# Decay rows by broadcast DMA and a GpSimd mask in place of four TensorE passes per pair of heads

### Which function is being tuned?

```python
xn = _layernorm(x, axis=-1)
zxbcdt = xn @ in_proj_w.T                   # z (8192), x (8192), B, C (1024 each), dt (128 heads)
xBC = _silu(causal_conv4(xBC))
dt = softplus(dt + dt_bias);  xs = x * dt;  Adt = -exp(A_log) * dt
A_cumsum = cumsum(Adt within a chunk)
L = exp(A_cumsum[i] - A_cumsum[j]) for j <= i, else 0
Y_diag = ((C_i . B_j) * L) @ xs             # inside a chunk
Y_off = C @ states_before_the_chunk * exp(A_cumsum)
y = (Y_diag + Y_off + D * x) * silu(z)
y = group_rms_norm(y) * norm_w
out = x + y @ out_proj_w.T + (xn @ dequantised_ffn_w.T + bias)
```

### What does the change do?

The cumulative sum is stored whole in DRAM. For each pair one DMA reads its two rows and writes them to all 128 partitions of one of two `em` buffers (1 MB in SBUF). GpSimd puts -1e30 above the diagonal with one affine_select over 128 x 2048, ScalarE takes exp in place. The spreads, the selection matrix and the split of the sum into two parts are gone. z is projected in one piece, before the product with the states. VectorE takes the first scores ahead of the first taps and the second scores ahead of the second taps, and writes its sum straight into `ys`; the buffer `ysum` is gone.

```diff
-            sp.wait_ge(dt_step, 19)
-            sp.dma_start(acs_d[0], wo_hi[:, 4 * HID:6 * HID].bitcast(F32)).then_inc(scratch_out, 16)
-            sp.dma_start(acs_d[1], wo_lo[:, 4 * HID:6 * HID].bitcast(F32)).then_inc(scratch_out, 16)
+            sp.wait_ge(dt_step, 16)
+            sp.dma_start(acs_d, em[1][:, 1, :]).then_inc(scratch_out, 16)
+
+            def load_rows(slot, q):
+
+                sp.dma_start(em[slot][:, :, :], acs_d[bass.ds(q * 2, 2), :].unsqueeze(0).to_broadcast([P, 2, SEQ])).then_inc(rows_in, 16)
 
...
             sp.dma_start(vec_d, tt).then_inc(scratch_out, 16)
+
+            sp.wait_ge(scratch_out, 48)
+            load_rows(0, 0)
...
-                        sp.wait_ge(row_spread, START + q * 4)
-                        for part in range(2):
-                            sp.dma_start(acs_row[MR + 2 * part:MR + 2 * part + 2, :].bitcast(F32),
-                                         acs_d[part][bass.ds(q * 2, 2), :]).then_inc(row_in, 16)
+                        sp.wait_ge(ydiag, START + q)
+                        load_rows((par + 1) % 2, (q + 1) % PAIRS)
...
+            def mask_rows(slot):
+
+                rows = em[slot][:, :, :].rearrange("p h (c i) -> p (h c) i", i=CH)
+                eng.affine_select(out=rows, in_=rows, compare_op=ALU.is_ge, fill=FAR, base=0,
+                                  pattern=[[0, 2 * NCH], [1, CH]], channel_multiplier=-1).then_inc(rows_masked, 1)
+
+            pool.wait_ge(rows_in, 16)
+            mask_rows(0)
             with pool.Fori(0, GROUPS) as g:
...
+                        pool.wait_ge(rows_in, (q + 2) * 16)
                         split_lo(1, slot_no(g, p) + 1)
+                        mask_rows((par + 1) % 2)
                         split_lo(0, slot_no(g, p) + 1)
 
-                        pool.wait_ge(y_hi_ready, START + g * HH)
-                        pool.wait_ge(y_lo_ready, START + g * HH)
                         y = ys[:, bass.ds(p * SEQ, SEQ)]
 
                         pool.wait_ge(res_added, START + q + 2)
-                        eng.tensor_tensor(ysum[:, CH:], ysum[:, CH:], yoff[:, CH:], ALU.add).then_inc(y_summed, 1)
+                        y_off = ys[:, bass.ds(p * SEQ + CH, SEQ - CH)]
+                        eng.tensor_tensor(y_off, y_off, yoff[:, CH:], ALU.add).then_inc(y_summed, 1)
                         pool.wait_ge(y_summed, START + q + 1)
                         pool.wait_ge(z_ready, START + q * 2 + 2)
-                        eng.tensor_tensor(y, ysum[:, :], zs[:, :], ALU.mult).then_inc(y_gated, 1)
+                        eng.tensor_tensor(y, y, zs[:, :], ALU.mult).then_inc(y_gated, 1)
                         pool.wait_ge(y_gated, START + q + 1)
...
-                        act.wait_ge(ydiag, START + q)
-
-                        def decays(h, half):
-
-                            act.wait_ge(row_spread, START + q * 4 + 2 * h + half + 1)
-                            for k in range(CPB):
-                                c = half * CPB + k
-                                ins = eng.activation(em[:, h, c * CH:(c + 1) * CH], ft[:, c * CH:(c + 1) * CH], ACT.Exp,
-                                                     bias=v[:, NEG_ACS + 2 * c + h:NEG_ACS + 2 * c + h + 1])
+                        act.wait_ge(rows_masked, q + 1)
+
+                        def decays(h):
+
+                            for c in range(NCH):
+                                e = em[par][:, h, c * CH:(c + 1) * CH]
+                                ins = eng.activation(e, e, ACT.Exp, bias=v[:, NEG_ACS + 2 * c + h:NEG_ACS + 2 * c + h + 1])
                             ins.then_inc(e_ready, 1)
 
                         def tap(half):
@@ -526,12 +521,10 @@
                                 act.wait_ge(res_added, START + q + 1)
                             first_tap(x_next, fa, half, cp)
 
+                        decays(0)
                         tap(0)
-                        decays(0, 0)
-                        decays(0, 1)
-                        decays(1, 0)
+                        decays(1)
                         tap(1)
-                        decays(1, 1)
...
-            a_hi, a_lo = wo_hi[:, 4 * HID:6 * HID], wo_lo[:, 4 * HID:6 * HID]
-            step(eng.tensor_copy(a_hi, e1))
-            step(eng.tensor_tensor(a_lo, e1, a_hi.bitcast(F32), ALU.subtract))
...
 
                             dve.wait_ge(g_kept, g * 2 + 2)
-                            dve.wait_ge(e_ready, START + q * 4 + 2 * h + 2)
-                            eng.scalar_tensor_tensor(out=em[:, h, :], in0=em[:, h, :], scalar=1.0, in1=g_T[:, :],
+                            dve.wait_ge(e_ready, q * 2 + h + 1)
+                            eng.scalar_tensor_tensor(out=em[par][:, h, :], in0=em[par][:, h, :], scalar=1.0, in1=g_T[:, :],
                                                      op0=ALU.min, op1=ALU.mult).then_inc(m_ready, 1)
 
+                        scores(0)
                         taps_of(x_next, fa, 0, cp, conv_no(g, p))
-                        scores(0)
...
+                        scores(1)
                         taps_of(x_next, fa, 1, cp, conv_no(g, p))
-                        scores(1)
...
                         dve.wait_ge(ydiag, START + q + 1)
-                        dve.wait_ge(y_gated, START + q)
-                        eng.scalar_tensor_tensor(out=ysum[:, :], in0=x_now[:, :], scalar=v[:, DCOL:DCOL + 1], in1=fy,
+                        dve.wait_ge(y_hi_ready, START + g * HH)
+                        dve.wait_ge(y_lo_ready, START + g * HH)
+                        eng.scalar_tensor_tensor(out=ys[:, bass.ds(p * SEQ, SEQ)], in0=x_now[:, :], scalar=v[:, DCOL:DCOL + 1], in1=fy,
...
                         project(ps_a, 1, slot_no(g, p), (0,))
                         pe.wait_ge(tile_added, START + g * 8)
-
-                        def spread(head, half):
-
-
-                            if head == 0:
-                                pe.wait_ge(xs_ready, q * 2 + half + 1)
-                            else:
-                                pe.wait_ge(e_ready, START + q * 4 + half + 1)
-                            eng.matmul(ps_t[:, half, :], sel[:, head, :], acs_row[:, half * HALF:(half + 1) * HALF],
-                                       start=True, stop=True).then_inc(row_spread, 1)
+                        project(ps_a, 1, slot_no(g, p), (1,))
 
                         def new_states(chunks):
                             for c in chunks:
                                 ins = eng.matmul(fn[:, c * CH:(c + 1) * CH], b_nat[:, c, :], xw[:, c, :], start=True, stop=True)
                             ins.then_inc(states_ready, 1)
 
-                        pe.wait_ge(row_in, (q + 1) * 32)
-                        spread(0, 0)
-                        project(ps_a, 1, slot_no(g, p), (1,), (0,))
-                        spread(0, 1)
-                        project(ps_a, 1, slot_no(g, p), (1,), (1, 2))
-                        spread(1, 0)
-                        project(ps_a, 1, slot_no(g, p), (1,), (3,))
-
                         pe.wait_ge(ffn_added, 8)
                         pe.wait_ge(yoff_scaled, START + q)
+                        pe.wait_ge(xs_ready, q * 2 + 1)
                         new_states(range(CPB))
-                        spread(1, 1)
+                        pe.wait_ge(xs_ready, q * 2 + 2)
                         new_states(range(CPB, NCH - 1))
-
-                        pe.wait_ge(e_ready, START + q * 4 + 3)
-                        project(ps_t, 0, slot_no(g, p), (0,))
+                        project(ps_t, 0, slot_no(g, p))
+
                         pe.wait_ge(s_step, q * 13 + 13)
                         for c in range(1, NCH):
                             ins = eng.matmul(fn[:, c * CH:(c + 1) * CH], st[:, c - 1, :], c_T[:, c * CH:(c + 1) * CH],
                                              start=True, stop=True)
                         ins.then_inc(yoff_done, 1)
-                        pe.wait_ge(e_ready, START + q * 4 + 4)
-                        project(ps_t, 0, slot_no(g, p), (1,))
-
 
                         pe.wait_ge(m_ready, q * 2 + 2)
                         pe.wait_ge(res_added, START + q + 1)
@@ -1005,7 +967,7 @@
                             cs = slice(c * CH, (c + 1) * CH)
                             for h in range(2):
                                 hs = slice(h * HEAD_DIM, (h + 1) * HEAD_DIM)
-                                ins = eng.matmul(fy[hs, cs], xs[:, c, hs], em[:, h, cs], start=True, stop=True)
+                                ins = eng.matmul(fy[hs, cs], xs[:, c, hs], em[par][:, h, cs], start=True, stop=True)
```

More of the change, by code:

```diff
@@ L34 @@
 NEG_ACS, DT, WD, DEC, DCOL, NCOL = 0, 16, 32, 48, 64, 65
-MR = CH // 2
 FAR = -1e30
@@ L69, in mamba_ffn_kernel @@
         cpar = [sb(f"cpar{s}", [P, TAPS + 1]) for s in range(2)]
-        acs_row = sb("acs_row", [MR + 4, SEQ], F32R)
         zs = sb("zs", [P, SEQ])
         yoff = sb("yoff", [P, SEQ])
-        ysum = sb("ysum", [P, SEQ])
```

(42 more changed lines are left out.)

### Where does the old version spend its time?

How to read it: one execution, slowest core, us unless ns; L and a number is a source line. 1 busy time by engine, 2 the same in 40 slices (tenths; PEclk the granted TensorE clock), 3 DMA queues, 4 the chain that set the end, 5 groups by cost and what they waited for, 6 DMA issues and landing times.

```text
span 1752.8 us, 34312 instructions
## 1 busy us (share of the span) xinstructions
PE 1696.5 (97%) x10208; PEld 1434.0 (82%) x10208; DVE 1277.3 (73%) x2268; ACT 961.1 (55%) x2002; POOL 866.4 (49%) x514
## 2 busy tenths in 40 slices
PE   3499999999999999999999999999999999999999
PEld 3388888888888888888888888888888888888887
DVE  4877876688748886588766887488865887578874
ACT  3536663567526664366635675266643665356751
POOL 2806762367605674077623676056740776236760
PEclk9699999999999999999999999999999999999999
DMA  4032221122102222022211221012210222112211
GB/s 160 32 115 72 76 71 32 30 66 83 48 24 59 65 73 52 3 72 73 71 30 30 66 83 48 23 59 66 75 49 6 71 71 71 30 30 66 83 41 48
DMA packets 68718, 101.59 MB, mean 58 GB/s; under 512 B 28129, under 2 KB 28129, under 8 KB 68577
## 3 DMA queue, kind: packets, MB, share of 16 engines
q1 hardware_dynamic: 68704, 101.44, 19.8%
HBM read 95.54 MB, written 5.87 MB: 58 GB/s over the span
## 4 chain that ended last, share of the span: by engine, by line
PE 91%; DVE 4%; issue 1%; SPq 1%; DMA 1%; ACT 1%; POOL 0%; DVEq 0%; ACTq 0%; POOLq 0%
PE ps L848 43%; PE ps L1041 19%; PE ps L1008 7%; PE ps L995 6%; PE ps L974 6%; PE ps L953 4%; PE ps L969 3%; PE ps L902 1%; DVE b_T L621 1%; PE ps L867 1%; DMA xT<-q_scale_dram 1%; DVE y_lo L806 1%; PE ps L1025 1%; SPq L216 1%; DVE em L681 1%
## 5 line engine op out<-in xcount | busy, mean ns | idle before, releaser
L311 POOL TENSOR_TENSOR w_lo<-w_raw,w_hi 128x512 fp32r<-128x512 f32 x150 | 195.9, 1309 | 723.9 <-ACT w_hi L405 700.4
L848 PE MATMUL ps<-xn_hi,w_hi 128*128 128x512 f32 x1184 | 483.9, 409 | 18.5 <-POOL w_lo L311 18.5
L848 PE MATMUL ps<-xn_hi,w_lo 128*128 128x512 f32 x1184 | 465.4, 393 | 0.0
L848 PE MATMUL ps<-xn_lo,w_hi 128*128 128x512 f32 x1184 | 464.6, 392 | 0.0
L621 DVE SCALAR_TENSOR_TENSOR xT<-ps,cpar,xT 128x512 f32<-128x512 f32 (+3 forms) x390 | 292.0, 749 | 80.0 <-ACT xT L409 70.7
L517 ACT ACTIVATE em<-ps,vec 128x128 f32<-128x128 f32 x1024 | 278.4, 398 | 0.0
L848 PEld LDWEIGHTS ps<-xn_hi,w_hi 128*128 128x128 f32 x1184 | 224.6, 190 | 62.2 <-issue 20.7
L848 PEld LDWEIGHTS ps<-xn_hi,w_lo 128*128 128x128 f32 x1184 | 223.4, 189 | 50.3
L848 PEld LDWEIGHTS ps<-xn_lo,w_hi 128*128 128x128 f32 x1184 | 224.8, 190 | 40.8
L409 ACT ACTIVATE xT<-ps,cpar 128x512 f32<-128x512 f32 x130 | 106.9, 822 | 242.1 <-PE ps L848 242.1
L806 DVE TENSOR_TENSOR y_lo<-ys,y_hi 128x512 fp32r<-128x512 f32 x128 | 105.3, 828 | 167.0 <-ACT y_hi L560 167.0
(11 more groups left out here) (154 smaller groups left out, 2570.0 us busy)
## 6 DMA issues: line engine op xcount, KB each, us to landing
w_raw<-w_in_dram SPq DMA_DIRECT2D x150, 256.0 KB, 3.3
yoff<-exp_cumsum SPq DMA_DIRECT2D x128, 224.0 KB, 3.6
wo_raw<-w_out_dram SPq DMA_DIRECT2D x64, 256.0 KB, 2.6
pair_vectors<-ys SPq DMA_DIRECT2D x1, 2112.0 KB, 7.8
vec<-pair_vectors SPq DMA_DIRECT2D x64, 33.0 KB, 2.5
acc<-x_dram SPq DMA_DIRECT2D x2, 1024.0 KB, 6.6
acs_row<-acs_parts SPq DMA_DIRECT2D x128, 8.0 KB
out_dram<-acc SPq DMA_DIRECT2D x8, 256.0 KB, 2.0
```

The costliest lines, as they stand in the source:

```text
L311: eng.tensor_tensor(w_lo[slot][:, :], w_raw[slot][:, :], w_hi[slot][:, :].bitcast(F32), ALU.subtract).then_inc(lo_ready[slot], 1)
L848: ins = eng.matmul(dst[:, h, :], w[slot][:, kt * P:(kt + 1) * P], a[:, kt, h * HALF:(h + 1) * HALF], start=(kt == 0 and n == 0), stop=(kt ...
```

### What were the times without the change?

| What | Before |
|---|---|
| median of three runs (lowest, highest) | 1753.01 us (1752.60, 1753.85) |
| span of the profiled execution | 1752.8 us |
| busy: PE, DVE, ACT, POOL | 97%, 73%, 55%, 49% |
| share of PE in the chain that ended last | 91% |
| busy in the stretch 559.79 to 578.40 us (about one pair): PE, DVE, POOL, ACT | 18.61, 15.28, 13.03, 12.71 us |
| granted TensorE clock in that stretch | 1.00 |
| DVE, setup: cast and subtraction of the cumulative sum (L685, L686) | 1.58 and 2.17 us |
| DMA over the span | 58 GB/s |

### What was expected?

The prediction took TensorE to bound the kernel, at 18.03 us per pair. Saving about 1.05 us over 64 pairs gave 1753 - 67 = 1686 us, said as 1685 with setup slightly better; 8 in 10 between 1676 and 1704.

### What happened to the run time?

Run time went up by 1.6%.

The kernel became slower: 1781.51 us median of four runs (1779.91 to 1783.57) against 1753.28 us, a ratio of 1.0162 with a 95% interval of 1.0147 to 1.0176.

A forecast was written before the change was run, and what follows sets the result against it.

The forecast's parts named there:

- Four spreads and a break in the projection off TensorE: TensorE, each pair: removing four spreads and one z projection break saves about 1.05 us, 67 us over 64 pairs.
- Setup gains and losses: Setup: 3.75 us less VectorE work against loading and masking the first rows; taken to cancel, give or take 4 us.
- The mask, about 2.2 us in GpSimd's idle time: GpSimd, each pair: one affine_select adds about 2.2 us beside the path, where GpSimd was idle for 4 us.
- A load of 1 MB that lands in about 6.6 us: Row load, each pair: lands in about 6.6 us, like x's load, beside the path; buffer free a pair ahead.
- The rival in which the broadcast load paces the pair: Row load takes about 16.5 us, a pair about 19, ending near 1815 us; slower overall given 0.05.
- VectorE keeps its work: VectorE, each pair: unchanged work, only about 1 us to spare; two scores now precede taps the next transposes need.
- The warning: VectorE, each pair: with scores ahead of taps, part of the gain could turn into waits; no size given.

### Why was the prediction wrong?

**The main cause.** A VectorE operation with both tensor inputs in SBUF did not get under way while a GpSimd operation on SBUF was running. The change moved both scores of a pair (128x1024, 1.22 us when nothing holds them) so that they fell into GpSimd operations. The first scores began with 2.20 us left of the gate multiply (y times silu(z)) and took 3.29 us; the second began with 0.94 us left of the subtraction that makes the low part of the next weights (`w_lo`) and took 2.02 us. With one input of the scores read from PSUM and nothing else changed, the kernel took 1687.37 us; with GpSimd made to wait for the scores, 1687.30 us; the change as it stands took 1781.51 us. That is 94 us, more than the 66 us that the change saves without the collisions.

The Trainium skill, "SBUF — State Buffer", section "SBUF: two separate sides", says that VectorE and GpSimd share a port pair under an exclusive lock, taken for a whole instruction, and that two SBUF inputs of a VectorE operation contend with a GpSimd operation that reads SBUF. This trace agrees: of the 128 scores 120 began beside a GpSimd operation, and each of these ended 1.07 to 1.09 us after it. With one input in PSUM the second scores began with 1.06 us of a GpSimd operation left and took 1.21 us.

**How 2.9 us of waiting became 1.75 us per pair.** After the change, ScalarE and VectorE close a loop in which nothing waits for TensorE (times in the trace after): SiLU of x, SiLU of z, a weight copy, the exp table load, the exps of the first head (580.08 to 586.60, 6.5 us), then first scores, taps, states, second scores, taps (586.60 to 598.94, 12.3 us). That is 18.86 us, the pair's period. The two waits make up (3.29 - 1.22) + (2.02 - 1.22) = 2.87 of it. Without them the loop takes 16.0 us, and TensorE's 17.05 us would set the pace again, as it did in both runs without collisions. The loss is 18.80 - 17.05 = 1.75 us per middle pair.

**Point by point.**

- Four spreads and a break in the projection off TensorE, put at about 1.05 us per pair and 67 us in all: right in mechanism and nearly in size. Without collisions a middle pair takes 17.05 us against 18.03, 0.98 us, and the spans differ by 1752.8 - 1686.5 = 66.3 us. That this meets the 67 is partly luck: about 62.6 us of it are in the pairs and passages, and 3.7 us are a loop that begins earlier, which the prediction had put at nothing.
- Setup gains and losses, taken to cancel, give or take 4 us: the pair loop began 4.0 us earlier, at the edge of that. Part of it may not come from the change's work: just ahead of the loop the granted clock stood at 0.50 for 17.1 us before and 13.7 us after. The kernel in which GpSimd waits has the same setup as the change, yet there it was 10.2 us and the loop began 2.2 us earlier still.
- The mask, about 2.2 us in GpSimd's idle time: its length was right, 2.00 us when it is not held. It also held the second scores of each group's first pair (2.8 us), at no price: that pair took 16.94 us with and without the hold. It cost something only in the second pair of a group, where the exps wait for it and the first scores then come just behind the gate multiply in place of just ahead of it; with mask and loads tiny that pair fell from 18.70 to 17.22 us.
- A load of 1 MB that lands in about 6.6 us, with its buffer free a pair ahead: it landed in 4.8 us, sooner. The rival in which the broadcast load paces the pair, near 1815 us, did not happen: with loads of 16 columns and a mask of 4 elements the scores were held just as long, and the kernel took 1780.69 us.
- VectorE keeps its work, has about 1 us to spare, and has its two scores ahead of the taps, so that part of the gain could turn into waits: this is the step that failed. (The spare time alone was not short: with one input in PSUM VectorE was busy 15.38 of a pair's 17.04 us.) The warning pointed at the right place, but with no mechanism and no size. Durations were carried over from other neighbours: 1.43 and 1.22 us in the trace before, the first beside a short square and the second in GpSimd's idle time. The records of before already ran from 1214 to 1573 ns, the longer ones beside the squares, and the prediction did not ask why. In place of 1.22 us each, the scores took 3.29 and 2.02 us in a middle pair. All of the gain turned into waits and 28 us more, and the range had no such case.

VectorE's new order did add to it. With the scores behind the taps again the kernel took 1740.98 us; in that order the second scores stand behind the second taps, and the SiLU of x does not wait for them. But the collisions stayed: in a later pair of a group the second scores and the wo_lo operation behind them took 2.03 and 2.49 us, and VectorE was busy 17.21 of 17.39 us; in the second and third pair the mask held the second scores to 3.00 and 2.89 us, and those pairs still took 18.8 us.

### What carries over to other kernels?

Before a VectorE operation with two SBUF inputs is moved, look at what GpSimd runs at its new time: here it cost its own length plus what was left of the GpSimd operation, less about 0.14 us, and the profile books the wait as busy time, not as idle. If it lies on the path, read one input from PSUM or let GpSimd wait for it: here a wait on the engine with time to spare was worth 94 us. A duration is safe to carry into a sum only with its neighbours; where a group's minimum and maximum differ (1214 and 1573 ns before, 1212 and 3310 after), ask first what the spread is.

### What was not expected of the hardware?

- The exclusion works both ways: the mask, begun 1.13 us before the second scores ended, took 2.99 us in place of 2.00, and the two squares, begun 0.90 us before the first scores ended, took 2.80 us in place of 2.04. In the kernel before, the scores stood between the two squares, which took 3.02 us.
- A GpSimd operation that reads the same SBUF rows twice is cheaper than one with two tensors: two squares of 128x512 took 2.04 us, 1.02 each, against 1.29 us for the w_lo subtraction and 1.28 us for a multiplication of two float32 tensors in the setup, both of the same shape.
- One DMA that writes two DRAM rows to 128 partitions, 1 MB, landed in 4.8 us, while the two halves of yoff, 224 KB each, took 3.6 us: the landing time grew far less than the size.
- The granted clock fell to 0.50 (1.2 GHz) for 3.4 us in the kernel with the tiny mask, from 467.43 us on, where TensorE was busy throughout. In the 20 us ahead it was busy 17.96, and it had stood idle for 2.04 us, until 0.84 us before the fall. The kernel after, busy 17.14 of 20.00 in the same stretch and idle for 2.02 us at the same place, kept 1.00 there; it fell once in its loop, at 676.2 us, behind a stretch much like it (17.18 of 20.00 busy, idle for 2.03 us). So what sets it off stayed open. The kernel before and the two kernels without collisions kept 1.00 from the first pair until their last microsecond.
